# A two-stack transformer block on one core: layer weights as one block loaded by sixths, and the last two pipeline passes of each stack written out

**Profiler page.** How to read it: one execution, slowest core, us unless ns; L and a number is a source line. 1 busy time by engine, 2 the same in 40 slices (tenths; PEclk the granted TensorE clock), 3 DMA queues, 4 the chain that set the end, 5 groups by cost and what they waited for, 6 DMA issues and landing times.

```text
span 4980.5 us, 198564 instructions
## 1 busy us (share of the span) xinstructions
PE 4250.6 (85%) x64016; PEld 2893.4 (58%) x64016; DVE 4506.0 (90%) x17659; ACT 3679.1 (74%) x8185; POOL 2962.3 (59%) x4309
## 2 busy tenths in 40 slices
PE   6999999999999966666666666579999999999998
PEld 4776767666666643333333333357676676767666
DVE  6999989898999979999999999879999899989998
ACT  4666666676766769999999999656666666666676
POOL 4655656555565537777777777555565555656554
PEclk8999999999999965555555555589999999999999
DMA  4234343434333321111111111133433334343433
GB/s 130 79 108 103 88 120 83 120 88 111 98 101 101 88 70 48 52 49 51 50 50 51 49 52 48 35 91 101 114 86 103 97 101 112 87 119 84 120 93 84
DMA packets 209960, 425.16 MB, mean 85 GB/s; under 512 B 32938, under 2 KB 63232, under 8 KB 208068
## 3 DMA queue, kind: packets, MB, share of 16 engines
q1 hardware_dynamic: 209860, 423.68, 31.2%
HBM read 313.20 MB, written 110.36 MB: 85 GB/s over the span
## 4 chain that ended last, share of the span: by engine, by line
DVE 29%; PE 27%; issue 4%; ACT 3%; DVEq 1%; POOL 0%; ACTq 0%; POOLq 0%
DVE arena L1181 15%; DVE arena L1188 9%; PE rings L573 8%; PE rings L584 4%; PE psM L651 3%; PE psX L604 3%; PE psX L634 2%; DVE arena L1071 2%; PE psM L677 2%; PE psM L686 1%; DVE arena L1069 1%; DVE arena L1037 1%; PE rings L616 1%; ACT arena L953 1%; PE psX L597 1%
## 5 line engine op out<-in xcount | busy, mean ns | idle before, releaser
L447 POOL TENSOR_TENSOR arena<-arena 128x512 f32<-128x512 f32 x784 | 976.3, 1274 | 882.8 <-DVE arena L1037 882.8
L953 ACT ACTIVATE arena<-arena 128x32 f32<-128x32 f32 x4096 | 1318.6, 322 | 66.6 <-DVE arena L1188 43.1
L573 PE MATMUL rings<-wqkv,arena 128*128 (+1 forms) x2400 | 1167.8, 610 | 8.8 <-ACT xres L812 7.5
L1037 DVE TENSOR_TENSOR arena<-rings,rope_tab 128x512 f32<-128x512 f32 x1600 | 993.6, 683 | 199.7 <-ACT arena L833 198.0
L455 POOL TENSOR_TENSOR arena<-arena 128x1024 f32<-128x1024 f32 x392 | 738.4, 1905 | 586.6 <-DVE arena L1010 586.3
L812 ACT ACTIVATE arena<-rings 128x512 f32<-128x512 f32 x806 | 440.0, 596 | 527.9 <-PE rings L584 458.0
L833 ACT ACTIVATE arena<-rings 128x512 f32<-128x512 f32 x800 | 478.6, 598 | 261.0 <-PE rings L573 249.3
L749 PE MATMUL rings<-arena 4*128 (+1 forms) x516 | 314.0, 710 | 386.1 <-DVE arena L1188 379.2
L573 PEld LDWEIGHTS rings<-wqkv,arena 128*128 128x128 f32 x2400 | 414.9, 191 | 332.0 <-issue 302.6
L523 POOL TENSOR_TENSOR arena<-arena 128x128 f32<-128x128 f32 x1024 | 422.0, 433 | 189.6 <-ACT arena L953 176.6
L1181 DVE SCALAR_TENSOR_TENSOR arena<-arena,rings 128x33 f32<-128x33 f32 x2049 | 490.1, 239 | 28.3 <-ACT arena L953 27.3
(11 more groups left out here) (142 smaller groups left out, 7468.9 us busy)
## 6 DMA issues: line engine op xcount, KB each, us to landing
arena<-v_dram SPq DMA_DIRECT2D x784, 256.0 KB, 4.8
v_dram<-v_al SPq DMA_DIRECT2D x200, 512.0 KB, 2.9
arena<-kq_dram SPq DMA_DIRECT2D x516, 128.0 KB, 2.5
wqkv<-in_ffn_Wqkv SPq DMA_DIRECT2D x13, 1536.0 KB
wo<-in_ffn_Wo SPq DMA_DIRECT2D x52, 128.0 KB
w<-in_ffn_W SPq DMA_DIRECT2D x13, 341.0 KB
kq_dram<-arena SPq DMA_DIRECT2D x16, 256.0 KB, 2.8
arena<-kq_dram SPq DMA_DIRECT2D x129, 16.0 KB
```

The lines of the kernel that those rows point to most:

```text
L447: ins = pool.tensor_tensor(dst[:, :, a:a + h], dst[:, :, a:a + h], src[:, :, h - a:DH - a], ALU.add)
L573: pe.matmul(bank if name != "v" else bank.rearrange("p (k d) -> p k d", d=DH), xs[:, b, :], w, start=True, stop=True).then_inc(done[name, ...
L953: act.activation(hist[:, s, g, 0:RN], arg[:, g, :], ACT.Tanh, scale=betas[:, s // BLOCK, 0, g, s % BLOCK:s % BLOCK + 1]).then_inc(state, 1)
L1037: ins = dv.tensor_tensor(dst[:, b, at:at + BANK].rearrange("p (h d) -> p h d", d=DH), src, tab, ALU.mult)
```

**Timings so far.**

- median of three runs: 4980.58 us
- profiled execution: 4982.92 us, span 4980.5 us
- TensorE matmul busy: 4250.6 us, 85%
- VectorE busy: 4506.0 us, 90%
- ScalarE busy: 3679.1 us, 74%
- GpSimd busy: 2962.3 us, 59%
- DMA read from HBM: 313.20 MB

**Task.**

```python
def attn_layer(x, Wqkv, qs, ksc, Wo):            # 16 heads of 64, windows of 32 and the one before
    q, k, v = split(x @ Wqkv)
    q, k = rotary(l2norm(q) * qs), rotary(l2norm(k) * ksc)
    return local_attention(q, k, v) @ Wo

def ffn_layer(x, g, bln, W1, b1, W2, b2):
    xn = layernorm(x) * g + bln
    a, gate = split(xn @ W1 + b1)                # 341 columns each
    return a * gelu(gate) @ W2 + b2

def stack(x):
    for i in range(6):
        x = attn_layer(shift_tokens(x), Wqkv[i], q_scale[i], k_scale[i], Wo[i]) + x
        x = ffn_layer(shift_tokens(x), ln_g[i], ln_b[i], W1[i], b1[i], W2[i], b2[i]) + x
    return x

x = x + 0.5 * stack(layernorm(x))
x = x + recurrence(layernorm(x))                 # 1024 steps, 8 heads of 32
x = x + 0.5 * stack(layernorm(x))
```

**Change tried.** Two things are done together. First, the host packs all weights of a layer, its columns and its scales into one array of 128 rows, which is one SBUF block with the earlier tensors as views; SyncE loads it in six transfers of 883 columns, one in each of the first six passes of the layer before, and the load after the last layer of the second stack is left out. Second, the loops of all engines end two passes earlier. The last two passes follow as straight code with only the steps whose tile exists: pass 46 has no step two ahead, pass 47 none ahead at all. TensorE, ScalarE and VectorE also have the last pair of layers outside of the loop over pairs.

```diff
+WIDTHS = {"wqkv": 3 * INNER, "wo": PAIRS * DIM, "w1": 2 * FF, "w2": len(FF_CUTS) * DIM, "cols": N_COLS, "scales": 2 * DH}
+AT = {name: sum(list(WIDTHS.values())[:n]) for n, name in enumerate(WIDTHS)}
+SIXTHS = 6
+SIXTH = -(-sum(WIDTHS.values()) // SIXTHS)
...
+def epilogue(order, iters):
+
+    return [(name, b, n + ahead, n) for n in range(iters - DEEP, iters) for name, b, ahead in order if n + ahead < iters]
...
-            def load_layer(l, half):
-                def put(dst, src):
-                    sp.dma_start(dst, src).then_inc(in_w, 16)
...
+            def load_sixth(l, half, n):
+                at = bass.ds(n * SIXTH, SIXTH)
+                sp.dma_start(layer_w[:, bass.ds(half, 1), at], layer_in[bass.ds(l, 1), :, at].rearrange("l p n -> p l n")).then_inc(in_w, 16)
...
-                with sp.Fori(0, layers) as l:
+                def layer(l, last):
 
                     await_(sp, "down", 0, ph, l * POS - 1)
                     sp.wait_ge(in_w, loads_of(ph, l))
-                    load_layer((l + 1) % layers, (l + 1) % 2)
-                    with sp.Fori(0, POS) as p:
+                    sp.sem_inc(apart_sp, 1)
+                    with sp.Fori(0, SIXTHS) as p:
+
+                        if not last or ph + 1 < phases:
+                            load_sixth((l + 1) % layers, (l + 1) % 2, p)
                         for name, b, ahead in SP_ORDER:
                             steps[name](ph, l * POS + p + ahead, b)
+
+                    if not last:
+                        with sp.Fori(SIXTHS, POS) as p:
+                            for name, b, ahead in SP_ORDER:
+                                steps[name](ph, l * POS + p + ahead, b)
...
-                with pe.Fori(0, layers // 2) as l2:
+                def layer(l2, half, passes):
+                    with pe.Fori(0, passes) as p:
+                        n = l2 * (2 * POS) + p + half * POS
+                        ring_now[0] = len(RING_FIRST)
+                        for name, b, ahead in PE_ORDER:
+                            steps[name](ph, n + ahead, b, n, half)
+
+                with pe.Fori(0, layers // 2 - 1) as l2:
                     for half in range(2):
-                        with pe.Fori(0, POS) as p:
-                            n = l2 * (2 * POS) + p + half * POS
-                            ring_now[0] = len(RING_FIRST)
-                            for name, b, ahead in PE_ORDER:
-                                steps[name](ph, n + ahead, b, n, half)
+                        layer(l2, half, POS)
+                layer(layers // 2 - 1, 0, POS)
+                layer(layers // 2 - 1, 1, POS - DEEP)
+                for name, b, i, n in epilogue(PE_ORDER, ITERS):
+                    if name in EMPTIES:
+                        ring_now[0] = len(RING_FIRST) + RING_STEPS.index((name, b))
+                    steps[name](ph, i, b, n, 1)
```

More of the change, by code:

```diff
@@ L92, with build @@
 ARENA = 26852
-def build(nc, x, tables, mask, ident_in, spread_in, cols_in, W_turned, b_beta,
-          Wqkv, q_scale, k_scale, Wo, W1, W2, b2, out, layers=LAYERS, phases=2):
+def build(nc, x, tables, mask, ident_in, spread_in, W_turned, b_beta,
+          layer_in, out, layers=LAYERS, phases=2):
     B, T, _ = x.shape
@@ L132, in build @@
         xmid = sb("xmid", [P, B, T + 1])
[L133 to L138, removed]
+        layer_w = sb("layer_w", [P, 2, SIXTHS * SIXTH])
+        wqkv, wo, w1, w2, cols, scales = (layer_w[:, :, AT[name]:AT[name] + n] for name, n in WIDTHS.items())
+        wo = wo.rearrange("p o (c n) -> p o c n", n=DIM)
+        w2 = w2.rearrange("p o (j n) -> p o j n", n=DIM)
+        scales = scales.rearrange("p o (t d) -> p o t d", d=DH)
         rope_base = sb("rope_base", [P, POS, 4, DH])
@@ L261, in build @@
         fin = sem("fin")
-        W_DMAS = 13
+        W_DMAS = SIXTHS
         C_DMAS = 3
@@ L282, in count @@
             per = PER.get(name, 1)
-            return i * per + ((ITERS + AHEAD[name, b]) * ph * per + (per if k is None else k) + BEGIN)
+            return i * per + (ITERS * ph * per + (per if k is None else k) + BEGIN)
         def await_(eng, name, b, ph, i, k=None):
@@ L292, in phase_over @@
         def phase_over(eng, ph, with_fin=True):
-            for (name, b), ahead in AHEAD.items():
-                await_(eng, name, b, ph, ITERS - 1 + ahead)
+            for name, b in AHEAD:
+                await_(eng, name, b, ph, ITERS - 1)
             if with_fin:
@@ L363, in _ @@
             sp.dma_start(masks[:, :, :], mask).then_inc(in_const, 16)
-            load_layer(0, 0)
+            for n in range(SIXTHS):
+                load_sixth(0, 0, n)
             begin(sp, SP_ORDER)
@@ L414, in _ @@
                     steps[name](ph, i, b)
-                with sp.Fori(0, layers) as l:
+                def layer(l, last):
                     await_(sp, "down", 0, ph, l * POS - 1)
                     sp.wait_ge(in_w, loads_of(ph, l))
-                    load_layer((l + 1) % layers, (l + 1) % 2)
-                    with sp.Fori(0, POS) as p:
+                    sp.sem_inc(apart_sp, 1)
+                    with sp.Fori(0, SIXTHS) as p:
+                        if not last or ph + 1 < phases:
+                            load_sixth((l + 1) % layers, (l + 1) % 2, p)
                         for name, b, ahead in SP_ORDER:
                             steps[name](ph, l * POS + p + ahead, b)
+                    if not last:
+                        with sp.Fori(SIXTHS, POS) as p:
+                            for name, b, ahead in SP_ORDER:
+                                steps[name](ph, l * POS + p + ahead, b)
+                assert SIXTHS == POS - DEEP
+                with sp.Fori(0, layers - 1) as l:
+                    layer(l, False)
+                layer(layers - 1, True)
+                for name, b, i, _ in epilogue(SP_ORDER, ITERS):
+                    steps[name](ph, i, b)
             sp.wait_ge(fin, 2 * phases - 1)
@@ L536, in _ @@
                     steps[name](ph, i, b)
[L537 to L540, removed]
+                with pool.Fori(0, ITERS - DEEP) as n:
+                    for name, b, ahead in POOL_ORDER:
+                        steps[name](ph, n + ahead, b)
+                for name, b, i, _ in epilogue(POOL_ORDER, ITERS):
+                    steps[name](ph, i, b)
         @block.tensor
@@ L556, in bank_for @@
                     at = k - len(RING_FIRST)
-                    name, b = RING_STEPS[at - 2]
-                    i = n + (AHEAD[name, b] - (1 if at < 2 else 0))
+                    back = 2
+                    while True:
+                        name, b = RING_STEPS[(at - back) % len(RING_STEPS)]
+                        i = n + (AHEAD[name, b] - (back - at + len(RING_STEPS) - 1) // len(RING_STEPS))
+                        if not isinstance(i, int) or i < ITERS:
+                            break
+                        back += 2
                     for e in EMPTIES[name]:
@@ L847, in tout @@
                     copy(kT[:, b, :, 0:WIN], kT[:, b, :, P:P + WIN]).then_inc(tail_copied[b], 1)
-                    act.wait_ge(tail_copied[b], i + ((ITERS + AHEAD["tout_k", b]) * ph + 1))
+                    act.wait_ge(tail_copied[b], i + (ITERS * ph + 1))
                 for c in range(2):
@@ L979, in _, with layer @@
                     steps[name](ph, i, b, 0, None)
-                with act.Fori(0, layers // 2) as l2:
-                    for half in range(2):
[L982 to L985, removed]
+                def layer(l2, half, passes):
+                    with act.Fori(0, passes) as p:
+                        n = l2 * (2 * POS) + p + half * POS
+                        for name, b, ahead in ACT_ORDER:
+                            steps[name](ph, n + ahead, b, half, n)
+                with act.Fori(0, layers // 2 - 1) as l2:
+                    for half in range(2):
+                        layer(l2, half, POS)
+                layer(layers // 2 - 1, 0, POS)
+                layer(layers // 2 - 1, 1, POS - DEEP)
+                for name, b, i, n in epilogue(ACT_ORDER, ITERS):
+                    steps[name](ph, i, b, 1, n)
                 phase_over(act, ph, with_fin=False)
@@ L1109, in down @@
                 await_(dv, "down", 0, ph, i)
-                await_(dv, "xcopy", 0, ph, i + 1)
+                if not (isinstance(i, int) and i + 1 == ITERS):
+                    await_(dv, "xcopy", 0, ph, i + 1)
                 residual(xres, xmid, psM[1], i).then_inc(done["xres", 0], 1)
@@ L1239, in _, with layer @@
                     base += LINKS.get(name, 0)
-                with dv.Fori(0, layers // 2) as l2:
-                    for half in range(2):
[L1242 to L1246, removed]
+                def layer(l2, half, passes):
+                    with dv.Fori(0, passes) as p:
+                        n = l2 * (2 * POS) + p + half * POS
+                        for name, b, ahead in DVE_ORDER:
```

(38 more changed lines are left out.)

**Effect.** Run time went down by 0.53%.

The changed kernel takes 4955.22 us, the median of four runs (4950.38 to 4959.41), against 4981.94 us for the kernel before in the same sessions. The ratio is 0.9947 (95% interval 0.993 to 0.9964), 26.7 us less. The forecast was 4918 us, 63 us less, with a range from 4890 to 4943.

What follows compares the result with a forecast made beforehand. In a stack TensorE and VectorE were taken to share the limit, at 34.04 us a pass. Ends 46 plus loads 20 minus new code 3 gave 63 us less: 4918 us, range 4890 to 4943.

Steps and rivals of the forecast that it cites:

- The ends: Last two passes of each stack, written out: 23 us less for a stack, 46 for both.
- 12 us of durations and 3 of handing over: Pass 47's remaining chain of one-tile steps, centring to down projection: estimated 15 us in all, so 18 us go.
- The loads: At borders of layers, loading by sixths removes the burst of 13 transfers: about 10 us less for each stack.
- new straight code may take back a few: Cost of the new straight code, set against the loads' saving: 3 us in the sum.
- The borders: Passes where layers meet, five in a stack: lose about 25 us a stack, partly to 13 transfers, partly to loop changes.
- The strongest way to the other side: Each sixth disturbs its pass by 2 us in 66 passes: 132 us against the 46 gained, giving 5067 us.

**Why the prediction was wrong in size.**

**The main cause.** The change made the kernel 26.7 us faster and not the forecast 63, mainly because TensorE waited longer for its own instructions where it enters other code in the second stack, and ran at the lower granted clock after these waits. The ends saved 37.4 us by the traces, and the loads by sixths alone 12.4 us; together that is 49.8, and some 23 us were given back. In the changed kernel's trace, passes 0 to 45 of stack two took 20.7 us more than before, nearly all of it where one loop ends and the next begins. The place of the code decides how much: moving TensorE's code of stack two by 86 empty instructions, with nothing else changed, took that stretch from 1571.29 to 1553.97 us and the kernel from 4955.22 to 4945.51. Moving the unchanged kernel before by 84, to the place at which the changed one's loops begin, made it 25.4 us slower (5006.95 against 4981.59). So place alone is shown to be worth 9.7 us in one kernel and 25.4 in the other, which is about the whole measured gain; that another place would give all of the 23 us back is not shown.

**What waits and where.** Inside a layer of the kernel before, 130 us long, the DMA queues moved no instructions; in the 60 us around a border they moved five pieces of 16 KB. In the second stack of the changed kernel TensorE stops in the middle of a burst of 128 small matmuls, 2 to 26 ahead of its end, for 2.65 to 5.24 us, and the timeline names no releaser. The DMA records do: in the eight traces, TensorE had 155 stops of over 1 us without a releaser in the stacks, and in every one of them a piece of 16 KB had just come; TensorE went on 1.2 to 2.2 us after the piece's end. In stops of less than 2 us the piece had started 0.3 to 2.0 us ahead of the stop; in those of over 3.1 us it (or a second one) started 0.3 to 6.2 us after it. In the Trainium skill, "Runtime: NRT & Kernel Launch", section "Instruction fetch mechanics", instructions come in blocks of 16 KiB (256 instructions), and a taken branch to a target outside the window forces a fetch before execution can go on. By the size of the pieces and by the stops where a loop is left, the traces agree. The section also has fetching hidden by the pace at which instructions are issued; that does not hold in these bursts, where the measurement decides: a burst runs in 1.5 to 2.1 us and has 128 matmuls and 128 weight loads, 256 instructions, as many as a piece. That a piece which ends in such a burst has the least other work to cover its arrival is argued and not shown.

**The clock makes a long stop dearer.** In or right after each of its six stops of over 1 us in passes 0 to 45 of stack two the granted clock fell, and the changed kernel ran a few us at the lower level of the granted clock (1.2 GHz in place of 2.4), 37.4 us in all, where the kernel before had 10.2 us. The same 16 matmuls of the output projection took 5.05 us there and 3.62 one pass later. So for the same 28352 matmuls TensorE was busy 11.4 us longer, and its stops grew by 7.2 us: these two are 18.6 of the 20.7 us. The clock's part is read from the trace's clock records. Over all eight traces the stretch grows with the time at the lower clock, row by row, and less strictly with the stops (those without a releaser, from 0.15 us on):

| kernel | passes 0 to 45 of stack two, us | stops, us | matmul busy, us | at the lower clock, us |
|---|---|---|---|---|
| before, with loads by sixths | 1541.54 | 9.5 | 1502.4 | 6.8 |
| before | 1550.55 | 17.5 | 1503.6 | 10.2 |
| changed, code moved by 86 | 1553.97 | 21.7 | 1505.8 | 13.6 |
| changed, code moved by 256 | 1559.80 | 20.0 | 1508.4 | 20.4 |
| changed, 2% of the weights' bytes | 1560.87 | 18.9 | 1510.2 | 27.2 |
| before, code moved by 84 | 1570.60 | 29.7 | 1513.0 | 34.0 |
| changed | 1571.29 | 24.7 | 1515.0 | 37.4 |
| changed, with the 13 transfers of before | 1577.35 | 32.4 | 1514.1 | 40.8 |

**The ends: right in mechanism, 46 us forecast, 37.4 measured.** With no projections two passes ahead and no attention one pass ahead, pass 47 was forecast at 15 us, and took 15.3; only this sum was read, and not its parts of 12 us of durations and 3 of handing over. Pass 46 was forecast to lose 5 us, and lost 2.2 in stack one (34.04 to 31.86) and 0.5 in stack two. It is now straight code that runs once, and TensorE stopped for instructions in both of its score bursts in stack one, where it had no such stop before:

```profile
1684.48 0.31 PE L620 MATMUL psX<-kT,arena 64*32 64x64 f32 x5 [1.41 <-issue]
...
1691.56 0.44 PE L620 MATMUL psX<-kT,arena 64*32 64x64 f32 x27 [1.87 <-issue]
```

**The loads: right in sign, 20 us forecast, 12.4 measured.** The forecast had 10 us for each stack. Loads by sixths with the old loops took 4969.47 us against 4981.89, and in the trace passes 0 to 45 gained 9.0 us in stack two and only 1.3 in stack one. The burst of 13 transfers was a real but smaller part of the loss at borders. That the weights' bytes make TensorE's long stops is not borne out: with 2% of them moved, and the 8.8 us of extra filling at the start taken off, the kernel stood at 4957 us, 2 us above the changed one, and the stops of 3 to 5 us were still there.

**The failed step.** The term of the sum that failed is the one for the new code: "new straight code may take back a few" was priced at 3 us, from no row of a trace. It measured about 23 by the sum above; with the written-out end and the old loads the ends saved 37.9 us and the kernel only 17.9, which is 20. Of the 36.3 us by which the forecast was off, 20 are this term, 8.6 the ends and 7.6 the loads. The borders, with 25 us lost in each stack before, were read as a cost that would shrink by 20 us. They were themselves the sign that entering other code costs 2 to 9 us here, and the change gave TensorE new code from the first stack's last pair of layers on: four copies of the pass where there were two, in each stack, and the written-out end besides, so that all loops of the second stack moved. The copies by themselves were no loss: in stack one, whose first loops kept their place, the border into the written-out pair became 6.3 us cheaper.

**The strongest way to the other side** had each sixth disturbing its pass by 2 us. It did not happen: passes inside a layer stayed at 33.85 to 34.1 us.

**What stays open.** What delays a piece, and so sets the length of a stop from 1 to 9 us, was not settled. In the first 2.4 us of the stop of 5.24 us, while no such piece moved, the DMA engines were 84% busy with other transfers; in a stop of 5.11 us of the kernel with 2% of the weights' bytes they were 4% busy in that time, so that this cannot be all of it. No run changed the values' own transfers. The one control that should have repeated the changed kernel, with the code moved by one whole piece, took 1559.80 us for the 45 passes and not 1571.29; it was at the lower clock for 20.4 us and not 37.4. A profile is one execution, and how much of such a difference is the spread from one to the next was not measured.

**What to carry to other kernels.**

Before a loop is copied or its end written out, look in the trace for idle time of TensorE without a releaser inside bursts of small matmuls, for instruction transfers beside it, and for a lower granted clock in windows of a few us after it, which slices of over 100 us do not show: together they are the price of each entry into other code, be it a jump back over a long loop or a step into a new one. Any code that is put in moves all code behind it. A difference of half a per cent between two versions of such a kernel may be the place of the code and nothing else; some empty instructions in a wait show it, as they made this kernel 10 us faster and the one before 25 us slower. Work that nobody reads is well removed at the end of a pipeline, where the remaining chain can be summed from durations, but the sum needs a term for code that runs once.

**What was unexpected of the hardware.**

- The place of TensorE's program, moved by 84 empty instructions, changed the time by 25.4 us in 4982 (0.5%), and the stops moved to other matmuls with it.
- A stop of 2.65 to 5.96 us for instructions came each time with a few us at the lower granted clock, which lasted beyond the stop. For the 20.7 us that stack two lost, this was the larger part: TensorE was busy 11.4 us longer for the same matmuls, and stood still 7.2 us longer.
- 128 empty semaphore increments on TensorE stood in waits of 20.54 and 18.38 us, at most 0.16 us for each. 86 of them fitted into a wait of about 14 us, around which the stretch grew by 1.5 us in the trace; 256 cost 15.6 us.
- Runs spread more with the code moved by 256 (ten, 4960.38 to 4977.85 us) than with it moved by 86 (four, 4944.11 to 4948.03). That longer stops make the spread is a guess.
